# Loading adj in bands of 32 whole rows from one issuing engine, with matmul passes of 256 rows

**Profile.** How to read it: one execution, slowest core, us unless ns; L and a number is a source line. 1 busy time by engine, 2 the same in 40 slices (tenths; PEclk the granted TensorE clock), 3 DMA queues, 4 the chain that set the end, 5 groups by cost and what they waited for, 6 DMA issues and landing times.

```text
span 779.6 us, 7328 instructions
## 1 busy us (share of the span) xinstructions
PE 570.3 (73%) x2368; PEld 205.3 (26%) x2368; DVE 608.6 (78%) x435; ACT 23.1 (3%) x57; POOL 48.8 (6%) x90
## 2 busy tenths in 40 slices
PE   2957677868768786876887677687768778777755
PEld 2712222313213231321323122232222223222221
DVE  1657787887888788888888888887888888788665
ACT  1400000000000000000000000000000000000000
POOL 0000010010101001010000101001010100101002
PEclk9989989979898998989979988998997889998968
DMA  9999999999999999999999999999999999999990
GB/s 308 319 301 350 360 361 363 369 370 368 372 369 370 370 370 371 369 371 370 369 372 368 370 368 369 368 367 369 367 369 369 369 371 368 369 366 334 285 282 26
DMA packets 159406, 272.88 MB, mean 350 GB/s; under 512 B 9152, under 2 KB 33856, under 8 KB 159264
## 3 DMA queue, kind: packets, MB, share of 16 engines
q1 hardware_dynamic: 79360, 136.46, 51.9%
q10 hardware_dynamic: 79312, 134.27, 50.9%
q0 software_dynamic: 720, 1.97, 0.7%
HBM read 270.57 MB, written 2.10 MB: 350 GB/s over the span
## 4 chain that ended last, share of the span: by engine, by line
DMA 69%; DVE 14%; issue 8%; ACTq 6%; PE 2%; ACT 1%; DVEq 0%; POOLq 0%; POOL 0%
DMA raw<-in_adj_dram 69%; DVE trn L369 11%; ACTq L152 3%; DVE trn L354 2%; ACTq L159 2%; PE h_ps L248 1%; PE acc L236 1%; PE rows_ps L273 0%; PE acc L261 0%; ACT x_t L198 0%; DVEq L364 0%; ACT sum_t L212 0%; DVE sum_t L323 0%; ACT L198 0%; ACTq L191 0%
## 5 line engine op out<-in xcount | busy, mean ns | idle before, releaser
L369 DVE STREAM_TRANSPOSE trn<-raw 128x2048 f32<-128x2048 f32 x244 | 549.6, 2290 | 146.3 <-DMA raw<-in_adj_dram 146.3
L261 PE MATMUL acc<-trn,h 128*64 128x512 f32 x2048 | 519.4, 665 | 176.7 <-DVE trn L369 171.4
L261 PEld LDWEIGHTS acc<-trn,h 128*64 128x64 f32 x2048 | 157.0, 152 | 527.3 <-issue 306.9
L413 POOL TENSOR_TENSOR var_eps<-moments,eps 128x4 f32<-128x4 f32 x16 | 3.1, 191 | 715.0 <-DVE moments L339 715.0
L273 PE MATMUL rows_ps<-fold,sum_t 128*128 128x64 f32 x128 | 33.3, 406 | 12.0 <-DVE sum_t L323 12.0
L273 PEld LDWEIGHTS rows_ps<-fold,sum_t 128*128 128x128 f32 x128 | 31.1, 327 | 25.2 <-DVE sum_t L323 13.8
L212 ACT ACTIVATE sum_t<-acc,bias_col 128x512 f32<-128x512 f32 x16 | 11.0, 688 | 725.8 <-PE acc L261 349.2
L354 DVE STREAM_TRANSPOSE trn<-raw 128x2048 f32<-128x2048 f32 (+1 forms) x13 | 27.1, 2123 | 3.2 <-DMA raw<-in_adj_dram 3.2
L323 DVE TENSOR_TENSOR sum_t<-sum_t,x_t 64x256 f32<-64x256 f32 x32 | 12.8, 401 | 14.4 <-ACT sum_t L212 14.2
L236 PE MATMUL acc<-ident,trn 128*64 128x128 f32 x128 | 11.0, 344 | 13.9 <-DMA trn<-in_x_dram 9.4
L415 POOL TENSOR_TENSOR rstd<-var_eps,minus_half 128x4 f32<-128x4 f32 x16 | 16.6, 1040 | 1.3
(11 more groups left out here) (16 smaller groups left out, 4.2 us busy)
## 6 DMA issues: line engine op xcount, KB each, us to landing
raw<-in_adj_dram SPq DMA_DIRECT2D x244, 512.0 KB, 13.4
raw<-in_adj_dram ACTq DMA_DIRECT2D x244, 512.0 KB, 14.0
raw<-in_adj_dram SPq DMA_DIRECT2D x22, 256.0 KB, 10.5
raw<-in_adj_dram ACTq DMA_DIRECT2D x22, 256.0 KB, 10.7
trn<-in_x_dram SPq DMA_DIRECT2D x1, 2048.0 KB, 8.4
out_dram<-normed POOLq DMA_DIRECT2D x15, 128.0 KB, 5.6
raw<-in_adj_dram SPq DMA_DIRECT2D x4, 128.0 KB, 8.6
raw<-in_adj_dram ACTq DMA_DIRECT2D x4, 128.0 KB, 8.0
```

The source lines that it names most:

```text
L261: last = nc.tensor.matmul(acc[parity][e * F:(e + 1) * F, :], h[:, chunk, :], trn[:, k % TRN, c, :, :].rearrange("p s q -> p (s q)"), start ...
L369: nc.vector.transpose(trn[:, k % TRN, c:c + HC, g * US:(g + 1) * US, :], raw[:, u % RAW, :].rearrange("p (s c r) -> p c s r", s=US, r=SQ)[ ...
```

**Old kernel.**

| what | value |
|---|---|
| time, median of 3 runs | 786.88 us (784.59 to 790.08) |
| profiled execution, span from first to last instruction | 779.6 us |
| TensorE matmul busy | 570.3 us (73%) |
| VectorE busy | 608.6 us (78%) |
| ScalarE, GpSimd busy | 23.1 us, 48.8 us |
| moved by DMA | 272.88 MB, mean 350 GB/s |
| chain that ended last | 69% loads of adj, 14% VectorE |
| mean granted TensorE clock | 0.890 |

**Reference program.**

```python
# x: 8192 x 64, adj: 8192 x 8192, W: 64 x 64, b: 64, all float32
h = x @ W
y = x + adj @ h + b
mean, var = y.mean(-1, keepdims=True), y.var(-1, keepdims=True)
out = (y - mean) / sqrt(var + 1e-5)
```

**Change tried.** A unit is now one band of 32 whole rows: 1 MB, one 8 KB run in each partition, in one of four raw buffers that are half as large. SyncE alone issues the four loads of 256 KB of each unit, quadrant by quadrant in the order 0, 2, 1, 3. `trn` holds two halves of 256 rows by all 8192 columns in place of two pieces of 512 rows; TensorE starts a half when its eight bands are turned, and goes through all 64 chunks with 256 rows at a time. The small loads of the last block are gone. GpSimd adds x in all blocks but the last, where VectorE still does. The turning back into rows stands at the start of the next block's TensorE work, and the statistics behind the tenth and eleventh unit of 16.

```diff
-    SUB = ROWS // SQ
+    HALF = ROWS // 2
+    UNITS = HALF // SQ
+    UPB = 2 * UNITS
     TILES = ROWS // P
-    WIDTH = 512
-    PIECES = QUAD // WIDTH
-    CPP = WIDTH // SQ
-    HC = CPP // 2
-    UNITS = 2 * PIECES
-    US = SUB // 2
     RAW = 4
-    TRN = 2
...
-    LOTS = {k: [(part, 0, SUB) for part in range(PARTS)] for k in range(1, PIECES)}
-    LOTS[PIECES - 1][-1:] = [(PARTS - 1, 0, US), (PARTS - 1, US, SUB)]
     XP = N // P
...
-        raw = sb("raw", [P, RAW, US * WIDTH])
-        trn = sb("trn", [P, TRN, CPP, SUB, SQ])
+        raw = sb("raw", [P, RAW, QUAD])
+        trn = sb("trn", [P, 2, CHUNKS, UNITS, SQ])
         h = sb("h", [P, CHUNKS, F])
...
-        adj_v = adj.rearrange("(b g s q) (a k w) -> b a k g q s w", g=2, s=US, q=SQ, a=NQ, k=PIECES)
-        adj_parts = adj.rearrange("(b s q) (a j w) -> b a j q s w", s=SUB, q=SQ, a=NQ, w=PC * SQ)
+        adj_v = adj.rearrange("(b u q) (a w) -> b u a q w", u=UPB, q=SQ, a=NQ)
+        x_t_blocks = x_t[:, :, :, :].rearrange("k (b v) a r -> k b a v r", b=BPQ)
...
-        def in_parts(b, k):
-            return isinstance(b, int) and b == LAST and k in LOTS
...
-        def load_unit(eng, b, u, quadrants):
+        def load_unit(eng, b, u):
             if not (isinstance(b, int) and b == 0 and u < RAW):
-                eng.wait_ge(half_ready, (b * UNITS + u - RAW + 1) * 2)
-            for a in quadrants:
-                at = slice(a * SQ, (a + 1) * SQ)
-                if not in_parts(b, u // 2):
-                    eng.dma_start(raw[at, u % RAW, :].rearrange("q (s w) -> q s w", w=WIDTH),
-                                  adj_v[b, a, u // 2, u % 2]).then_inc(unit_landed[u % RAW], 16)
-            if in_parts(b, u // 2):
-                k = u // 2
-                for n, (part, s0, s1) in enumerate(LOTS[k]):
-                    if part // 2 == u % 2:
-                        for a in quadrants:
-                            eng.dma_start(part_slot(k, part)[a * SQ:(a + 1) * SQ, s0:s1],
-                                          adj_parts[b, a, k * PARTS + part][:, s0:s1]
-                                          ).then_inc(lot_landed[k][n], 16)
...
-            half = US * WIDTH // 2
-            return raw[:, u % RAW, (part % 2) * half:(part % 2 + 1) * half].rearrange(
-                "p (s w) -> p s w", s=SUB)
+                eng.wait_ge(unit_turned, b * UPB + u - RAW + 1)
+            for a in (0, 2, 1, 3):
+                eng.dma_start(raw[a * SQ:(a + 1) * SQ, u % RAW, :],
+                              adj_v[b, u, a]).then_inc(unit_landed[u % RAW], 16)
...
-                for u in range(UNITS):
-                    load_unit(sp, b, u, (0, 1))
+                for u in range(UPB):
+                    load_unit(sp, b, u)
...
-            for u in range(RAW):
-                load_unit(act, 0, u, (2, 3))
...
-                for u in range(UNITS):
-                    if not (peeled and parity == 0 and u < RAW):
-                        load_unit(act, b, u, (2, 3))
-                    if u == 6 and not (peeled and parity == 0):
-                        evacuate(b - 1, 1 - parity)
+                first = peeled and parity == 0
+                if not first:
+                    evacuate(b - 1, 1 - parity)
...
-            def multiply(b, parity, k, chunks):
-                for c in chunks:
-                    chunk = k * CPP + c
-                    e = chunk % 2
-                    last = nc.tensor.matmul(acc[parity][e * F:(e + 1) * F, :], h[:, chunk, :],
-                                            trn[:, k % TRN, c, :, :].rearrange("p s q -> p (s q)"),
-                                            start=(chunk < 2), stop=(chunk >= CHUNKS - 2))
+            def multiply(parity, half):
+                for c in range(CHUNKS):
+                    e = c % 2
+                    last = nc.tensor.matmul(
+                        acc[parity][e * F:(e + 1) * F, half * HALF:(half + 1) * HALF], h[:, c, :],
+                        trn[:, half, c, :, :].rearrange("p s q -> p (s q)"),
+                        start=(c < 2), stop=(c >= CHUNKS - 2))
                 return last
...
-                pe.wait_ge(sum_ready, b + 1)
+                pe.wait_ge(sum_ready, (b + 1) * 2)
...
+                if not first:
+                    to_rows(b - 1, 1 - parity, peeled)
...
-                for k in range(PIECES):
-                    if in_parts(b, k):
-                        for part in range(PARTS):
-                            lots = sum(p <= part for p, _, _ in LOTS[k])
-                            pe.wait_ge(half_ready, (b * UNITS + 2 * k) * 2 + lots)
-                            last = multiply(b, parity, k, range(part * PC, (part + 1) * PC))
-                            if part % 2:
-                                last.then_inc(half_used, 1)
-                    else:
-                        for half in range(2):
-                            pe.wait_ge(half_ready, (b * UNITS + 2 * k + 1) * 2 + half + 1)
-                            multiply(b, parity, k, range(half * HC, (half + 1) * HC)).then_inc(half_used, 1)
-                    if k == 1 and not first:
-                        to_rows(b - 1, 1 - parity, peeled)
+                for half in range(2):
+                    pe.wait_ge(unit_turned, b * UPB + (half + 1) * UNITS)
+                    multiply(parity, half).then_inc(half_used, 1)
...
+        def add_x(eng, b, parity):
+            eng.wait_ge(sum_left, b + 1)
+            for e in range(2):
+                at = slice(e * F, (e + 1) * F)
+                part = sum_t[at, parity, :].rearrange("k (v e r) -> k e v r", e=2, r=SQ)[:, e]
+                last = eng.tensor_tensor(part, part, x_t_blocks[at, b % BPQ, b // BPQ], ALU.add)
+                last.then_inc(sum_ready, 1)
...
-                for u in range(UNITS):
-                    k, g = u // 2, u % 2
-                    if in_parts(b, k):
-                        for n, (part, s0, s1) in enumerate(LOTS[k]):
-                            if part // 2 != g:
-                                continue
-                            dve.wait_ge(lot_landed[k][n], 16 * NQ)
-                            if part % 2 == 0:
-                                dve.wait_ge(half_used, (b * PIECES + k - TRN) * 2 + g + 1)
-                            nc.vector.transpose(
-                                trn[:, k % TRN, part * PC:(part + 1) * PC, s0:s1, :],
-                                part_slot(k, part)[:, s0:s1].rearrange("p s (c r) -> p c s r", r=SQ),
-                            ).then_inc(half_ready, 1)
-                    else:
-                        dve.wait_ge(unit_landed[u % RAW], (b * (UNITS // RAW) + u // RAW + 1) * 16 * NQ)
-                        for half in range(2):
-                            if g == 0:
-                                if not (first and k < TRN):
-                                    dve.wait_ge(half_used, (b * PIECES + k - TRN) * 2 + half + 1)
-                                elif k == TRN - 1 and half == 1:
-                                    dve.wait_ge(x_transposed, GROUPS)
-                            c = half * HC
-                            nc.vector.transpose(
-                                trn[:, k % TRN, c:c + HC, g * US:(g + 1) * US, :],
-                                raw[:, u % RAW, :].rearrange("p (s c r) -> p c s r", s=US, r=SQ)[:, c:c + HC],
-                            ).then_inc(half_ready, 1)
+                for u in range(UPB):
+                    half, s = u // UNITS, u % UNITS
+                    dve.wait_ge(unit_landed[u % RAW], (b * (UPB // RAW) + u // RAW + 1) * 16 * NQ)
+                    if s == 0:
+                        if not first:
+                            dve.wait_ge(half_used, b * 2 + half - 1)
+                        elif half == 1:
+                            dve.wait_ge(x_transposed, GROUPS)
+                    nc.vector.transpose(
+                        trn[:, half, :, s, :],
+                        raw[:, u % RAW, :].rearrange("p (c r) -> p c r", r=SQ)).then_inc(unit_turned, 1)
                     if not first:
-                        if u == 3:
-                            add_x(b - 1, 1 - parity)
-                        elif u == 5:
+                        if u == 9:
                             row_stats(b - 1, peeled)
-                        elif u == 6:
+                        elif u == 10:
                             row_moments(b - 1)
             over_blocks(ENG.DVE, body)
-            add_x(LAST, LAST % 2)
+            add_x(dve, LAST, LAST % 2)
...
+                add_x(pool, b, b)
...
+                    add_x(pool, i * 2 + parity, parity)
...
+            add_x(pool, LAST - 1, (LAST - 1) % 2)
```

More of the change, by code:

```diff
@@ L28, in gnn_residual_layernorm @@
     BLOCKS = N // ROWS
-    SUB = ROWS // SQ
+    HALF = ROWS // 2
+    UNITS = HALF // SQ
+    UPB = 2 * UNITS
     TILES = ROWS // P
-    WIDTH = 512
-    PIECES = QUAD // WIDTH
-    CPP = WIDTH // SQ
-    HC = CPP // 2
-    UNITS = 2 * PIECES
```

(58 more changed lines are left out.)

**Outcome.** The edit cost 43.8% of the run time.

The changed kernel takes 1136.68 us (median of 4 runs, 1135.06 to 1140.48) where the kernel before takes 788.48 us (784.59 to 792.96). The ratio is 1.438, 95% interval 1.4285 to 1.4479: far slower, 337 us above the upper end of the forecast range.

A forecast was written before the change was run, and what follows sets the result against it. The prediction took the load stream as the bound: 60 us start plus 639 us at 398 GB/s ends near 699, plus 28 tail, 7 from span to time and 4 for little slack: 738 us, 8 times in 10 between 712 and 800.

The forecast's parts named there:

- the line: Load stream of adj: straight line through 2 KB runs (88.8 ns) and 512 B runs (28.9 ns), extrapolated to about 398 GB/s.
- Both rows: Profile rows of the kernel before, at 16 engines: 2 KB runs at 369 GB/s, last block's 512 B runs at 283 GB/s.
- The rival: Load stream: one queue by quadrants, half as much in flight, 345 GB/s, 832 us; slower by over 1% had chance 0.17.
- The tail: After the last band lands: one transpose, a half of 64 chunks (16 us), 9.5 us to the end; 28 us, 18 before.
- VectorE's transposes: VectorE in each 16.8 MB block: 16 transposes at 2.25 us plus about 2 us of statistics, 38 us of 42.2.
- one half: TensorE's matmuls on 256 rows: 14 us a half, some 17 us with slow restarts, against 21 us.
- The issuing: SyncE issuing four loads a unit, about 0.4 us each: 1.6 us out of 2.6 us.

**Why the prediction was wrong.**

**The main cause.** The changed kernel took 1137 us instead of 788 because its single queue sends loads that each write only one quadrant, 32 neighbouring partitions. The packets of the DMA engines are then held up, at a DMA share of 1.01, and the stream of adj falls from 369 to 245 GB/s. This is shown by one edit: with the very same reads, queue, load size and buffers, but each load written to every fourth partition of all 128, the kernel took 756 us, the stream ran at 372 GB/s, and an 8 KB packet took 332 ns on average (median 309) instead of 528 (median 534). The reverse holds as well: the kernel before, with SyncE alone issuing its loads of 2 KB runs by quadrant, took 1216 us, at 227 GB/s.

**Which partitions share.** Quadrants 0 and 1 are on one side and 2 and 3 on the other. With the order 0, 1, 2, 3 in place of 0, 2, 1, 3 the changed kernel took 1242 us. With its loads divided over two queues it took 981 us when the queues wrote opposite sides (0 and 1 against 2 and 3), and 1182 us when they wrote the same side (0 and 2 against 1 and 3). In these three runs the quarter of the columns that is read goes with the quadrant, so they don't by themselves exclude a share of the reads. The Trainium skill, "SBUF — State Buffer", section "Door 1: The DMA port swizzle (why `[64,N]` ≈ `[32,N]`)", says that partitions 0 to 63 reach 8 of 16 ports, 64 to 127 the other 8, for about 218 GB/s a half and 436 GB/s in all. The runs agree roughly: 225 GB/s with the order that stays on one side for two loads, 3% above that figure for a half, 245 GB/s with the order that changes at each load, and 422 GB/s when every load spans all 128 partitions. The Trainium skill, on the same page, section "Can I just issue two DMAs to hit both halves?", says no, only one transfer over all 128 partitions does. Here the measurement differs and decides, since the kernel before reached 369 GB/s with two queues on opposite sides.

**The step that failed.** The forecast drew a line through the cost of 512 B and 2 KB runs and read off 398 GB/s for 8 KB runs. For the runs' length alone the line was not too high: with one load over all 128 partitions for a unit, the 8 KB runs gave 422 GB/s. What failed is that this rate was taken over for loads that no longer share the engines with a second queue on the other side; the stream ran at 245 GB/s. Both rows behind the line came from the old arrangement, two queues on opposite sides, and the change took away just that. The stream was forecast to end near 699 us and ended at 1105 us.

**The rival was named but priced too low.** The forecast had "one queue writing one quadrant of 32 partitions at a time, and half as much in flight" as its way to slower, at 345 GB/s and 832 us. Its first half was the mechanism, with 245 GB/s for its size. Its second half was not: with the same four small buffers the stream reached 422 GB/s when every load wrote all partitions. The 345 rested on no row, and the range stopped at 800 us, short of this rival's own 832. If one quadrant at a time were taken to halve the full rate of 369 to 398, an estimate, the far end of the range would have stood near 190 GB/s, and 245 would have lain inside.

**The other terms.** The tail was forecast at 28 us, and the last transpose begins 29.2 us before the end of the span: 2.3 us, 16.7 us for the half's 64 chunks, 10.2 us for the rest. VectorE's transposes took 2.31 us for 2.25 us forecast, and one half took TensorE 15.6 to 16.7 us for 14 to 17. The issuing was under-priced: 0.4 us a load was forecast, and SyncE issued one each 0.50 us in the changed kernel, 2.0 us of the 2.6 us that a unit was forecast to take, so this alone would not have broken the forecast. With the loads spread over every fourth partition it was 0.66 us, 2.6 us a unit, which was then the limit: the chain was 73% SyncE. One load over all 128 partitions for a unit, which also reads other rows together, took the kernel from 756 to 684 us. Those two runs form other sums than the reference, since the data lies in other partitions, so they price the stream and are no kernel to use.

**What stays open.** With 8 KB runs and two queues on opposite sides the stream reached 290 GB/s, where 2 KB runs in the kernel before reached 369. Long runs and small buffers cost nothing where one load writes all partitions (422 GB/s), and with small loads as well the stream still reached 372, so the loss lies in how such loads meet at quadrants. Packets took 458 ns with the DMA share at 1.02, so it isn't a lack of work in flight. Whether it is the length of time for which an engine stays on one side was not tried. Nor was the order 0, 1, 2, 3 tried with spread partitions, which would show whether the reads have a part in its 9%.

**What to carry to other kernels.**

For every load, ask which partitions all loads in flight write together, not only how long its runs are. A price read from rows with two queues on opposite sides doesn't hold for one queue that goes by quadrants: 369 GB/s became 227 here. If a DMA share of 1.0 stands beside a falling rate, as 1.01 beside 245 GB/s here, the packets are being held up: look at their duration and at what they write before blaming the queue, the buffers or the source. When a load is re-shaped, look at the outermost dimension of its source, and count issue time per load against the bytes it brings.

**What the runs showed of the hardware that was not expected.**

- The order of four equal loads in one queue is worth 9%: 1137 us for quadrants 0, 2, 1, 3, and 1242 us for 0, 1, 2, 3 (each with the quarter of the columns that it holds).
- A load whose source had 4 as its outermost dimension ran on 4 engines by its 4 completions, at a DMA share of 0.25 and 106 GB/s, though it brought 1 MB to 128 partitions; with 128 as the outermost dimension the same size gave 422 GB/s.
- This one core read from HBM at 422 GB/s through most of the span, with 8 KB runs at a pitch of 32 KB.
- SyncE issued 256 KB loads 0.50 us apart when each went to 32 neighbouring partitions, and 0.66 us apart when the same load went to every fourth partition.
